# A macaron layer on eight cores: the first stage walked by token tiles, weights laid out by partitions, six blocks transposed by their loads

**Profiler page.** How to read it: one execution, slowest core, us unless ns; L and a number is a source line. 1 busy time by engine, 2 the same in 40 slices (tenths; PEclk the granted TensorE clock), 3 DMA queues, 4 the chain that set the end, 5 groups by cost and what they waited for, 6 DMA issues and landing times.

```text
span 1799.7 us, 27175 instructions; the slowest of 8 cores (1785.5 to 1799.7 us)
## 1 busy us (share of the span) xinstructions
PE 1607.8 (89%) x7944; PEld 740.2 (41%) x8102; DVE 1024.1 (57%) x1908; ACT 909.6 (51%) x1410; POOL 326.8 (18%) x908
## 2 busy tenths in 40 slices
PE   1477799999999897999999999999999999999982
PEld 0243244444443343444444444444444444444430
DVE  4585365475567456454546363636364676777653
ACT  1365476675687761415050504141424577777764
POOL 3532112122223232010101011110311001111111
PEclk9888899999999898999999999999999999999996
DMA  8765613262286446323232323141423114333223
GB/s 197 143 205 162 102 48 112 89 156 85 94 166 155 154 139 202 83 82 99 78 94 76 112 70 118 55 133 36 135 71 95 24 71 116 96 94 118 94 94 117
DMA packets 153711, 196.57 MB, mean 109 GB/s; under 512 B 101344, under 2 KB 113120, under 8 KB 152032
## 3 DMA queue, kind: packets, MB, share of 16 engines
q1 hardware_dynamic: 121664, 104.89, 21.3%
q0 software_dynamic: 31904, 89.93, 17.2%
HBM read 106.45 MB, written 80.74 MB: 104 GB/s over the span
## 4 chain that ended last, share of the span: by engine, by line
PE 77%; ACT 7%; issue 7%; DVE 5%; POOL 2%; DMA 1%; SPq 0%; DVEq 0%; ACTq 0%; POOLq 0%
PE ps L400 19%; PE ps L483 12%; PE ps L389 10%; PE ps L472 6%; PE ps L534 5%; PE ps L547 5%; PE ps L562 5%; PE ps L411 5%; PE ps L458 3%; PE ps L506 2%; PE ps L551 2%; ACT h_a L727 2%; ACT xtok L671 1%; ACT h_c L727 1%; PE ps L361 1%
## 5 line engine op out<-in xcount | busy, mean ns | idle before, releaser
L671 ACT ACTIVATE xtok<-xr,st_nmr,st_r 128x1024 bf16<-128x1024 f32 x32 | 39.7, 1241 | 329.7 <-POOL st_nmr L1342 329.7
L400 PE MATMUL ps<-h_a,w 128*128 128x512 bf16 x752 | 180.8, 396 | 24.5 <-ACT h_a L727 22.0
L400 PE MATMUL ps<-h_c,w 128*128 128x512 bf16 x752 | 174.4, 385 | 18.1 <-ACT h_c L727 17.2
L829 ACT ACTIVATE ebuf<-ps 128x512 bf16<-128x512 f32 x128 | 76.1, 595 | 129.0 <-PE ps L483 126.1
L389 PE MATMUL ps<-xt,w 128*128 128x512 bf16 x496 | 130.9, 381 | 1.0 <-issue 0.2
L400 PEld LDWEIGHTS ps<-h_a,w 128*128 128x128 bf16 x768 | 75.7, 101 | 127.6 <-issue 51.5
L400 PEld LDWEIGHTS ps<-h_c,w 128*128 128x128 bf16 x768 | 73.9, 99 | 117.2 <-issue 37.3
L534 PE MATMUL ps<-wmo,sq 128*128 128x512 bf16 x502 | 118.9, 382 | 1.1 <-DVE xr L1203 0.6
L1304 POOL TENSOR_SCALAR tmp<-mv 128x1 f32<-128x1 f32 (+1 forms) x40 | 9.0, 225 | 589.7 <-DVE mv L934 589.4
L472 PE MATMUL ps<-wvo,xt 128*128 128x512 bf16 x497 | 112.2, 379 | 0.8
L483 PE MATMUL ps<-xt,wk_sb 128*128 128x512 bf16 x504 | 111.4, 379 | 0.4
(11 more groups left out here) (211 smaller groups left out, 3015.5 us busy)
## 6 DMA issues: line engine op xcount, KB each, us to landing
x_d<-xr POOLq DMA_DIRECT2D x64, 512.0 KB, 3.3
xr<-x_d SPq DMA_DIRECT2D x64, 512.0 KB, 3.4
x_ring<-hs SPq DMA_DIRECT2D x32, 512.0 KB, 6.4
xr<-hs SPq DMA_DIRECT2D x32, 512.0 KB, 8.2
xn_d<-xtok POOLq DMA_DIRECT2D x64, 256.0 KB, 3.2
out<-xr POOLq DMA_DIRECT2D x32, 512.0 KB, 3.1
sk_d<-sk SPq DMA_DIRECT2D x7, 1024.0 KB, 5.3
xn_d<-spill POOLq DMA_DIRECT2D x6, 1024.0 KB, 5.8
```

Source lines behind the costliest of these rows:

```text
L400: i = te.matmul(out=ps[:, bks[et], :], lhsT=w2[:, kt, et * 128:(et + 1) * 128], rhs=ffn[ph]["h1"][:, kt, :], start=(kt == 0), stop=(kt == ...
L829: s.activation(out=ebuf[:, n % 2, :], in_=ps[:, bk, :], func=AF.Exp).then_inc(*e_ok.up(n))
```

**Timings so far.**

- time, median of 3: 1801.47 us
- lowest: 1800.42 us
- profiled execution: time, span: 1801.28 us, 1799.7 us
- PE busy: 1607.8 us (89%)
- DVE, ACT, POOL busy: 1024.1, 909.6, 326.8 us
- DMA: 196.57 MB, mean 109 GB/s
- chain that ended last: PE 77%, ACT 7%, issue 7%, DVE 5%, POOL 2%

**Computes.**

```python
x = x + 0.5 * ffn(layernorm(x))        # one macaron half
x = x + attention(layernorm(x))        # causal linear attention plus a memory
x = x + 0.5 * ffn(layernorm(x))        # the other half, same weights

def ffn(x):
    gf = global_net(x.mean(axis=1, keepdims=True))      # mean over all 4096 tokens
    out = x
    for _ in range(3):                                  # three cycles
        h = gelu(out @ w1 + b1)      # 1024 -> 1024
        h = gelu(h @ w2 + b2)        # 1024 -> 512
        h = gelu(h @ w3 + b3)        # 512 -> 256
        tf = sigmoid(h @ w4 + b4)    # 256 -> 1
        coupling = 0.1 + adaptive_range * (0.7 * gf + 0.3 * tf - 0.5) * 2.0
        out = out + coupling * twist(out)   # four quarters of the features, permuted, with signs
    return out
```

**Patch.**

- Weights come in a layout by partitions, so that one load carries two or four row tiles: 10 loads instead of 32 in stage P. The loads of `hs` after the fourth tile wait for `w1`.
- Only blocks 0 and 1 are transposed on PE. The normalized tiles of all blocks are stored by tokens and blocks 2 to 7 of stage A come back through a transposing load. The sums over tokens are PE matmuls with one column (`token_sums`), as stage B had them.
- Stage P goes tile by tile: statistics on POOL for pairs of tiles, a second `xtok`, normalizing ahead, and one third of a U/V feature tile's work (three groups) at listed tiles. Beside blocks 0 and 1 it computes 10 of the 24 groups of block 2, in a third buffer of U and V.
- Stage A: the other 14 groups of block 2 are done in block 0, block b computes b+2 ahead for b = 1 and 2; the folds of `wvo` alone are in block 3, those of `wmo` in block 5.

```diff
-FOLD = [(3, 2, 0), (3, 2, 0), (3, 3, 0)]
+FILL_FIRST = [(0, 0, 0), (2, 2, 5), (2, 3, 0)]
+FOLD_ONLY = [(1, 1, 3), (1, 1, 3), (3, 3, 0)]
+FOLD_MORE = [(3, 2, 0), (3, 2, 0), (3, 3, 0)]
+AHEAD = {"A": [2, 3, 4, None, 5, 6, 7, None], "C": [1, 2, 3, 4, 5, 6, 7, None]}
+FOLD_V, FOLD_M = 3, 5
+P_UV = {**{4 + i: (0, i) for i in range(8)}, **{12 + i: (1, i) for i in range(5)},
+        18: (1, 5), 19: (1, 6), 20: (1, 7), 24: (2, 0), 25: (2, 1)}
...
         # tensor program, stage P
-        for b in range(NB):
-            transposes("P", b)
-            for g in P_UV0[b]:
-                uv_group("A", 0, g)
...
+        transposes("P", 0)
+        token_sums("P", 0)
+        for i in range(4, 32):
...
+            if i in P_UV:
+                for g in range(3):
+                    uv_group("A", P_UV[i][0], 3 * P_UV[i][1] + g)
+            if i == 10:
+                transposes("P", 1)
+                token_sums("P", 1)
+            if i in P_SUMS:
+                token_sums("P", P_SUMS[i])
+        token_sums("P", NB - 1)
+        uv_group("A", 2, 6)
+        uv_group("A", 2, 7)
+        gnet("A", 1)
...
         # GpSimd program, stage P
-        def load(dst, src, n, signal, key, width):
-            for t in range(n):
-                g.dma_start(out=dst[:, t, 0:width],
-                            in_=src[t * 128:(t + 1) * 128, :]).then_inc(*signal.up(key, 16))
+        def load(dst, src, n, step, signal, key):
+            for t in range(0, n, step):
+                g.dma_start(out=dst[:, t:t + step, :],
+                            in_=src[:, t:t + step, :]).then_inc(*signal.up(key, 16))
...
-        load(w1, cw1, DT, w1_ld, "w1", D)
-        statistics("P", 0)
-        load(w2, cw2, DT, w2_ld, "w2", 512)
-        load(w3, cw3, 4, w2_ld, "w2", 256)
-        statistics("P", 1)
-        load(gw1a, gw1, DT, gw_ld, "A", 512)
-        load(gw2a, gw2, 4, gw_ld, "A", 256)
+        load(w1, cw1, DT, 2, w1_ld, "w1")
+        for j in range(2 * NB):
+            pair_statistics(j)
+            if j % 2 == 1:
+                block_statistics(j // 2)
+            if j == 2:
+                load(w2, cw2, DT, 4, w2_ld, "w2")
+                load(w3, cw3, 4, 4, w2_ld, "w2")
+            if j == 6:
+                load(gw1a, gw1, DT, 4, gw_ld, "A")
+                load(gw2a, gw2, 4, 4, gw_ld, "A")
...
         # SyncE program, stage P
         for i in range(SEQ // 128):
+            if i == 4:
+                q.wait_ge(*w1_ld.at("w1"))
+            if i == 24:
+                load_xt("A", 2)
+            if i == 28:
+                load_xt("A", 3)
             if i >= 8:
                 q.wait_ge(*xn_ok.at(("P", (i - 8) // 4, i % 4)))
             q.dma_start(out=x0_ring[:, i % 8, :],
                         in_=hs[i * 128:(i + 1) * 128, :]).then_inc(*x0_ld[i % 8].up(i, 16))
+            if i >= 16:
+                store_normalized(i - 8)
...
             q.dma_start(out=xt[:, b % 2], in_=src[b],
-                        transpose=(ph != "A")).then_inc(*xt_ld[b % 2].up((ph, b), 16))
+                        transpose=True).then_inc(*xt_ld[b % 2].up((ph, b), 16))
```

More of the change, by code:

```diff
@@ L37 @@
 FILL = [(2, 2, 5), (2, 2, 5), (3, 3, 0)]
[L40 to L43, removed]
-FOLD = [(3, 2, 0), (3, 2, 0), (3, 3, 0)]
+FILL_FIRST = [(0, 0, 0), (2, 2, 5), (2, 3, 0)]
+FOLD_ONLY = [(1, 1, 3), (1, 1, 3), (3, 3, 0)]
+FOLD_MORE = [(3, 2, 0), (3, 2, 0), (3, 3, 0)]
+VALUES = [(1, 1, 1), (1, 1, 1), (1, 1, 0)]
+AHEAD = {"A": [2, 3, 4, None, 5, 6, 7, None], "C": [1, 2, 3, 4, 5, 6, 7, None]}
+SLOT = {"A": [0, 1, 2, 0, 1, 0, 1, 0], "C": [0, 1, 0, 1, 0, 1, 0, 1]}
+FOLD_V, FOLD_M = 3, 5
+P_UV = {**{4 + i: (0, i) for i in range(8)}, **{12 + i: (1, i) for i in range(5)},
+        18: (1, 5), 19: (1, 6), 20: (1, 7), 24: (2, 0), 25: (2, 1)}
+P_L2, P_L3, P_L4 = 17, 19, 20
+P_SUMS = {4 * b + 7: b for b in range(2, NB - 1)}
+P_LAST = 10
 QK_ORDER = ["qk"] + ["kq"] * (NB - 1)
@@ L55, in qk_key, with part, fillers @@
     return "QK", QK_ORDER[n // 16][n % 16 // 8], n // 16, n % 8
[L58 to L66, removed]
+def part(table, k, place, first=0):
+    first += sum(sum(f) for f in table[:k]) + sum(table[k][:place])
+    return range(first, first + table[k][place])
+def fillers(ph, b, k, place):
+    items = []
+    ahead = AHEAD[ph][b]
+    if ph == "A" and b == 0:
+        items += [("UV", ahead, g) for g in part(FILL_FIRST, k, place, P_LAST)]
+    elif ahead is not None:
+        items += [("UV", ahead, g) for g in part(FILL, k, place)]
+    if ph == "A" and b == FOLD_V:
+        items += [("F", "v", g) for g in part(FOLD_ONLY, k, place)]
+    if ph == "A" and b == FOLD_M:
+        items += [("F", "m", g) for g in part(FOLD_MORE, k, place)]
+    if ph == "A" and b == NB - 1:
+        items += [("VO", 0, g) for g in part(VALUES, k, place)]
+    return items
 class Signal:
@@ L125, in emit @@
     hs = din("hs", [SEQ, D])
[L126 to L135, removed]
+    wqT = din("wqT", [128, DT, D])
+    wkT = din("wkT", [128, DT, D])
+    wv = din("wv", [128, DT, D])
+    woT = din("woT", [128, DT, D])
+    memT = din("memT", [128, DT, D])
+    cw1 = din("cw1", [128, DT, D])
+    cw2 = din("cw2", [128, DT, 512])
+    cw3 = din("cw3", [128, 4, 256])
+    gw1 = din("gw1", [128, DT, 512])
+    gw2 = din("gw2", [128, 4, 256])
     packed = din("packed", [128, P_N])
     out = nc.dram_tensor("out", [SEQ, D], F32, kind="ExternalOutput").ap()
-    xn1_d = nc.dram_tensor("xn1_d", [NB, 128, DT, T], BF16, kind="Internal").ap()
+    xn1_d = nc.dram_tensor("xn1_d", [NB, T, D], BF16, kind="Internal").ap()
     xn2_d = nc.dram_tensor("xn2_d", [NB, T, D], BF16, kind="Internal").ap()
@@ L275, in emit @@
     xt_ld = [sig(f"xt_ld{i}") for i in range(2)]
-    spill_st = [sig(f"spill_st{i}") for i in range(2)]
+    xn1_st = [sig(f"xn1_st{i}") for i in range(8)]
     xn2_st = [sig(f"xn2_st{i}") for i in range(4)]
@@ L320, in spread_buffer, with uv_buffers, xtok_tile @@
         return tq_7[:, tt, :] if b == NB - 1 else tq_a[:, tt % 2, :]
+    def uv_buffers(ph, b):
+        return ffn[ph]["u"][SLOT[ph][b]], ffn[ph]["v"][SLOT[ph][b]]
+    def xtok_tile(ph, b, tt):
+        return (xtok_b if ph == "P" and b % 2 == 1 else xtok)[:, tt, :]
     def xt_item(ph, b):
@@ L373, in uv_group @@
         def uv_group(ph, b, g):
-            et, part = g // 3, g % 3
+            et, which = g // 3, g % 3
             cols = slice(et * 128, (et + 1) * 128)
@@ L382, in uv_group @@
             for n in range(4):
-                if part == 0:
+                if which == 0:
                     lhs, rhs = w1[:, K_TILES[n], cols], ffn[ph]["xs"][:, n, :]
-                elif part == 1:
+                elif which == 1:
                     lhs, rhs = w1[:, U_TILES[n], cols], xt[:, slot, U_TILES[n], :]
@@ L485, in qk_group, with token_sums @@
             i.then_inc(bank_full[bk], 1)
-        def token_sums(b):
-            bk = take(("M", b))
+        def token_sums(ph, b):
+            bk = take(("M", ph, b))
             for dt in range(DT):
@@ L567, in filler @@
         def filler(ph, b, k, place):
[L568 to L575, removed]
+            for kind, which, g in fillers(ph, b, k, place):
+                if kind == "UV":
+                    uv_group(ph, which, g)
+                elif kind == "F":
+                    fold_group(which, g)
+                else:
+                    value_group(0, g)
         def cycle(ph, b, k):
@@ L589, in tensor_program @@
                   start=True, stop=True).then_inc(bank_full[bk], 1)
-        for b in range(NB):
-            transposes("P", b)
-            for g in P_UV0[b]:
-                uv_group("A", 0, g)
-            if b == 5:
+        transposes("P", 0)
+        token_sums("P", 0)
+        for i in range(4, 32):
+            if i == P_L2:
                 layer2("A", 0, 0)
-            if b == 6:
+            if i == P_L3:
                 layer3("A", 0, 0)
-            if b == 7:
+            if i == P_L4:
                 layer4("A", 0, 0)
[L600 to L603, removed]
+            if i in P_UV:
[10 more added lines that the diff above has]
+        gnet("A", 1)
+        uv_group("A", 2, 8)
+        gnet("A", 2)
+        uv_group("A", 2, 9)
+        gnet("A", 3)
         for b in range(NB):
@@ L655, in normalize @@
                 if b > 0 and tt == 0:
-                    s.wait_ge(*full_at(("M", b - 1)))
-            elif tt == 0 and (ph, b) != ("P", 0):
-                s.wait_ge(*full_at(("T", "P", b - 1 if ph == "P" else NB - 1, 3)))
+                    s.wait_ge(*full_at(("M", "B", b - 1)))
+            elif b >= 2:
+                s.wait_ge(*full_at(("M", "P", b - 2)))
+                if b >= 4:
+                    s.wait_ge(*xn1_st[i % 8].at(i - 8))
             if ph == "P":
                 s.wait_ge(*x0_ld[i % 8].at(i))
-                s.wait_ge(*stat_ok.at((ph, b)))
+                s.wait_ge(*stat_ok.at(i // 2))
                 src, scale, bias = x0_ring[:, i % 8, :], st_r[:, i:i + 1], st_nmr[:, i:i + 1]
```

(200 more changed lines are left out.)

124 lines of the change are left out of this document (59 added, 65 removed).

**Forecast.** For the first 240 us the prediction took DMA as the limit left after POOL's loads and the ACT and PE turns: 24 us saved there plus 18 us from block 2's groups, together 42 to 45 us, giving 1757 us, from 1732 to 1785.

**Effect.** The edit saved 4.0% of the run time.

The changed kernel took 1736.51 us (1734.07 to 1740.23), 0.9602 of the kernel before, interval 0.951 to 0.9694: faster, by about 65 us against the 1801.47 us above. (Executions that a die at a clearly lower clock made slower are left out of every time here; one run of before at 1824.3 us is kept and makes the interval wide.)

A forecast was written before the change was run, and what follows sets the result against it.

The forecast's parts named there:

- both terms of its sum: Stage P 24 us shorter, with the global net at 150 us, and 18 us off stage A; together 42 to 45 us.
- block 2's groups: Stage A: 24 groups at 0.87 us, 21 us, leave its full blocks, ten into stage P, fourteen into block 0; 18 us counted.
- POOL no longer stands behind its own weight loads: First 240 us: POOL, owing the statistics, sat behind its weight loads, 22.6 us for the eighth of w1; afterwards 10 loads.
- The turns of ACT and PE, block by block: First 240 us: later ACT, PE and ACT took turns by block, DMA at 0.62 to 0.71; normalizing then stops waiting for evictions.
- the pace of DMA in the first stage: Ahead of the global net: DMA remains the limit, 29 to 30 MB, 165 us at 0.71 busy, about 145 at 0.8.
- a short tail: End of stage P: after about 145 us of DMA, a short tail puts the global net at 150 us.
- The share of 0.8: First stage: DMA share assumed for the changed kernel, against 0.71 before; about 145 us for 29 to 30 MB.
- 11 us of gaps: Block 0 of stage A: PE's idle time ahead of layer 2, to take most of the fourteen groups of block 2.
- The moved folds: Stage A: moving the folds to other blocks changes nothing in sum.
- The way in which it could have ended slower: Stage P: hs loads, held for w1, then sharing a queue with stores and transposing loads, stretch it to 205 us; 1815 us.
- Token sums: Stage P: eight token sums come, about 0.8 us each, as six blocks of PE transposes go; not counted again.

**Why the prediction was right, and where its sizes were off.**

The forecast was 1757 us, 1732 to 1785; it came out at 1736.5, 4.5 us inside the lower end. The direction and the causes it named were right, the gain was half as large again as forecast, 65 instead of 44 us: both terms of its sum, stage P and block 2's groups, were sized too small.

*The main cause: POOL no longer stands behind its own weight loads.* Before, the first statistics of layer norm came at 29.7 us, though DVE had its sums ready at 16.1 us, and those of block 1 at 53.1 us, since POOL stood at the issue of weight loads for 22.6, 10.5 and 10.1 us. With the weights laid out by partitions and nothing else changed, the global net, whose start ends stage P, the first layer norm, came 23.0 us earlier; with the layout taken out of the changed kernel it came 28.4 us later. The prediction named this cause and didn't price it by itself. The Trainium skill, "DMA: Bandwidth & Descriptors", section "Issuing engines are not separate DMA queues", says that the time a sequencer needs to start a DMA is usually small relative to the DMA. The first seven loads of w1 agree: they went out in 3.9 us, with a median of 16.6 us from issue to landing for the eight. The eighth does not: POOL stood 22.6 us ahead of it. What POOL stood for the profile does not show.

*The turns of ACT and PE, block by block.* The second cause that was named is smaller. All of the change but the layout, the walk by tiles above all, moved the global net by 8.3 us with the old layout and by 13.7 us with the new one (148.1 to 134.4). How much of this is owed to those turns, and how much to the other parts of the walk, has not been separated.

*The step that was mis-sized: the pace of DMA in the first stage.* The prediction took DMA for the limit that is left: 29 to 30 MB ahead of the global net at a DMA share of 0.8, 145 us, and a short tail, 150 us in all. The bytes were right: 223 GB/s over 135 us are 30.1 MB. The pace was not: the share was 0.85 over the stretch and 0.97 from 60 to 120 us, at 262 GB/s, and the global net started at 134.6 us, although the tail behind the last load of `hs`, which landed at 123.7 us, was 11 and not 5 us. 24 us had been forecast for stage P; on the slowest cores it was 38.7, as a mean of the cores 36.7 us. The share of 0.8 was assumed, with nothing in the profile of before behind it. POOL's waits were a part of what had kept it lower there: with the layout alone the share up to the global net rose from 0.70 to 0.78. That DMA is the one limit of the new stage is not shown: in the chain up to the global net the products of U and V have 38% of the time and the loads of `hs` 17%.

*Block 2's groups.* 18 us were forecast: 24 groups at 0.87 us, 21 us, less 3 that wouldn't fit in the gaps of block 0. With the groups and the folds put back where they had been, stage A, from the global net to the first product of attention, took 22.6 us longer. From the global net to the last pass of block 0 it took 42.0 us before and, with 14 groups more in it, 42.9 us after on the slowest cores (42.1 and 42.2 us as means of the eight). The busy times of that stretch, before and after (PE, PEld, DVE, ACT, POOL; granted clock, DMA share, GB/s):

```profile
173.30:215.30 42.00, 25.66 (x126) 9.95 (x127) 18.00 (x31) 21.16 (x32) 5.31 (x10) 0.83 0.79 127
134.60:177.50 42.90, 37.10 (x194) 16.29 (x193) 23.59 (x38) 23.65 (x38) 1.06 (x2) 0.92 0.75 147
```

The prediction counted 11 us of gaps, PE's waits ahead of layer 2; in this stretch PE stood idle for 16.3 us before and for 5.8 us after. So the gaps took in nearly all, and the deduction of 3 us was too large. Stage A as a whole gained 25.3 us. The 2.7 us that putting the groups back did not return lie in the last block: from the last pass of block 6 to that of block 7 it took 50.2 us before and 47.4 us with the groups put back, as means of the cores. Why it got shorter is open.

*The moved folds.* For the fold of `wmo` the passes show that moving it changes nothing in sum: blocks 4 and 5 together took 128.9 us before and after, with this fold moved from the first to the second. The fold of `wvo` moved together with block 2's groups and was not measured apart.

*The way in which it could have ended slower.* The loads of `hs`, held until w1 has landed and sharing a queue with stores and transposing loads, were to stretch the stage. The wait itself costs nothing: without it the global net came 2.5 us later. The transposing loads do cost: in the changed kernel with block 2's groups put back, moving these loads behind the last load of `hs` brought the global net 7.7 us earlier. That is a fifth of what the stage gained.

*Token sums.* They were priced at 0.8 us each by the global net's matmuls with one column; in the chain a sum of 32 takes 0.78 us.

**What to carry to other kernels.**

Where an engine both computes and issues loads, look in the chain for the time between two loads in a row: a stretch of 20 us there delays all of that engine's arithmetic, and fewer, larger loads can be worth more than a new order of the work. Work that fills gaps is best moved out of blocks in which PE is full into stretches in which it stands idle; what is won is then nearly its whole matmul time. Count such gaps as all idle time of PE in the stretch, not as the waits of one layer. When an estimate rests on DMA, count the bytes, and take the pace from a stretch in which DMA had nothing to wait for, not from the average of a stage that something else held up.

**What the runs showed of the hardware.**

A transposing load of 1 MB keeps SyncE far longer than a plain one. The issues of SyncE in the changed kernel (start, length, what):

```profile
88.40 0.33 SPq L1599 DMA_DIRECT2D x_ring<-hs  x1
88.82 1.30 SPq L1587 DMA_DIRECT2D xn_d<-xtok_b  x1
90.44 6.72 SPq L1568 DMA_TRANSPOSE xt<-xn_d  x1
97.29 0.49 SPq L1599 DMA_DIRECT2D x_ring<-hs  x1
...
103.22 8.97 SPq L1568 DMA_TRANSPOSE xt<-xn_d  x1
```

From 60 to 120 us a plain load of 512 KB was issued in 0.33 to 0.86 us, the two transposing ones of 1 MB in 6.7 and 9.0 us, and what stood behind them in the queue waited. In the kernel before, four plain loads of 1 MB into `xt` took 0.32 to 0.33 us each to issue, and the 16 transposing ones of its later stages 3.7 to 13.3 us, with a median of 4.4. With both moved behind the loads of `hs`, the first of them took even longer to issue:

```profile
130.75 33.44 SPq L1558 DMA_TRANSPOSE xt<-xn_d  x1
```

From issue to landing the count and median are, for the plain loads of `xt` and the transposing loads of its later stages in the kernel before, then for the transposing loads in the first 400 us of the changed kernel:

```profile
xt<-xn_d SPq DMA_DIRECT2D x6, 1024.0 KB, 7.5
xt<-xn_d SPq DMA_TRANSPOSE x16, 6.8
```

```profile
xt<-xn_d SPq DMA_TRANSPOSE x5, 11.6
```

The Trainium skill, "Advanced Engine Details and Errata", section "X-Bar Transpose (TRN2)", has transposing DMAs as fast as regular ones. The kernel before agrees, 6.8 against 7.5 us; the first five of the changed kernel, at 11.6 us, do not, and the traffic around them differed.

The granted clock of TensorE was 1.00 in the stretch from 40 to 60 us, in which PE was busy throughout, and 0.69 and 0.63 from 100 to 140 us, in which it was busy for 8.6 and 8.7 us of each 20. With block 2's groups put back, at 2.2 and 3.6 us of 20, it was 0.55 and 0.50; 0.50 is the lower of its two levels, 1.2 of 2.4 GHz. From 180 to 240 us it was 1.00 after and 0.88 before; with block 2's groups put back it was 1.00 there too, and yet stage A took 453.9 us, so that the clock in that stretch isn't what shortened stage A. From the global net to the last pass of block 0 it was 0.92 in the changed kernel and 0.78 with the groups put back; what this is worth is inside the 22.6 us and not separated.
